# Gated scan: step products one step later, decays behind evictions, feed-forward passes spread differently over the scan steps

**Profile.** The page is one execution under the profiler, slowest core; times in us unless marked ns, Lnnn a source line. Parts: engine busy times, 40 slices in busy tenths (PEclk is TensorE's granted clock), DMA queues, the critical chain, the costliest instruction groups (busy, mean ns, idle before and its releaser), DMA issues.

```text
span 1110.4 us, 16059 instructions
## 1 busy us (share of the span) xinstructions
PE 1039.4 (94%) x6088; PEld 418.4 (38%) x6100; DVE 738.7 (67%) x1196; ACT 678.7 (61%) x1140; POOL 169.9 (15%) x119
## 2 busy tenths in 40 slices
PE   8899999989999999999999999999989979999998
PEld 5233333335433333333333334443334323334443
DVE  3688327346999999999999721226888898881110
ACT  4787525356188888888888773467566746624331
POOL 0222631006000000000000000000333332440000
PEclk9899999999999999999999999999999999999999
DMA  8000000038870320303000000000000000000000
GB/s 273 1 1 1 0 1 0 0 130 241 258 129 4 65 54 15 64 14 55 8 4 8 9 1 1 0 1 0 1 0 1 1 0 1 1 10 1 9 10 9
DMA packets 30243, 38.37 MB, mean 35 GB/s; under 512 B 7004, under 2 KB 21340, under 8 KB 29784
## 3 DMA queue, kind: packets, MB, share of 16 engines
q1 hardware_dynamic: 30168, 37.36, 13.2%
HBM read 23.23 MB, written 13.86 MB: 33 GB/s over the span
## 4 chain that ended last, share of the span: by engine, by line
PE 59%; DVE 13%; ACT 8%; issue 2%; another core or an unknown queue 1%; DVEq 0%; ACTq 0%
PE PS L1536 17%; PE PS L1059 9%; PE PS L1035 6%; DVE ffn L947 6%; ACT arena L1069 3%; PE PS L1521 2%; PE PS L937 2%; PE PS L1524 2%; PE PS L1547 2%; DVE PS L1084 2%; PE PS L1603 1%; PE PS L1101 1%; ACT arena L1075 1%; PE PS L1713 1%; PE PS L1002 1%
## 5 line engine op out<-in xcount | busy, mean ns | idle before, releaser
L1069 ACT ACTIVATE arena<-PS 128x384 f32<-128x384 f32 (+1 forms) x512 | 257.9, 546 | 81.4 <-PE PS L1035 68.8
L947 DVE CUSTOM_DVE_ANT_0 ffn<-PS,XP 128x1024 bf16<-128x1024 f32 x256 | 301.4, 1217 | 6.7 <-PE PS L937 5.0
L937 PE MATMUL PS<-arena 48*128 48x512 bf16 (+3 forms) x704 | 172.2, 323 | 5.6 <-DVE MX L947 5.5
L1035 PE MATMUL PS<-arena 50*128 50x512 bf16 (+3 forms) x640 | 169.1, 317 | 1.7 <-ACT arena L1069 1.7
L1059 PE MATMUL PS<-arena 128*32 128x256 f32 x2048 | 161.2, 390 | 1.4 <-ACT arena L1080 0.5
L1566 ACT ACTIVATE arena<-PS,w_scl 128x512 f32<-128x512 f32 x64 | 43.5, 687 | 136.5 <-PE PS L1536 136.3
L1536 PE MATMUL PS<-arena,w_h2T 128*128 128x512 f32 x256 | 116.0, 599 | 0.0
L1536 PE MATMUL PS<-arena,w_h1T 128*128 128x512 f32 x256 | 115.3, 594 | 0.4 <-DVE arena L1575 0.4
L1035 PEld LDWEIGHTS PS<-arena 50*128 50x128 bf16 x640 | 49.3, 93 | 101.2 <-ACT arena L1069 66.0
L1750 DVE TENSOR_TENSOR_SCAN arena<-arena 128x512 f32<-128x512 f32 x64 | 81.7, 1276 | 0.3
L1536 PEld LDWEIGHTS PS<-arena,w_h2T 128*128 128x128 f32 x256 | 48.8, 192 | 59.1 <-issue 56.6
(11 more groups left out here) (233 smaller groups left out, 1564.0 us busy)
## 6 DMA issues: line engine op xcount, KB each, us to landing
arena<-scr SPq DMA_DIRECT2D x64, 192.0 KB, 5.8
scr<-arena SPq DMA_DIRECT2D x16, 384.0 KB, 4.8
scr<-arena SPq DMA_DIRECT2D x16, 256.0 KB, 4.4
scr<-arena SPq DMA_DIRECT2D x16, 128.0 KB, 2.9
XP<-xT SPq DMA_DIRECT2D x1, 1024.0 KB, 4.9
w_h1T<-h1T SPq DMA_DIRECT2D x1, 1024.0 KB, 6.3
w_h2T<-h2T SPq DMA_DIRECT2D x1, 1024.0 KB, 8.0
out_xT<-XR SPq DMA_DIRECT2D x4, 256.0 KB, 2.2
```

What stands on the lines that cost most here:

```text
L937: mm = t.matmul(PS[:, bank, k0 - lo:k1 - lo], packed(m, g, v, slice(q * P, (q + 1) * P), KP), packed(m, g, 2 + v, slice(k0, k1), KP), star ...
L947: v.tensor_tensor_reduce(JUNK[:, u % 2, :], PS[:, bank:bank + 2, :].rearrange("p a b -> p (a b)"), STRIP[:, at:at + S], 1.0, -3.0e38, ALU. ...
L1035: mm = t.matmul(PS[:, score_bank(T, i), at:at + b_ - a_], packed(n, g, 2 + v, slice(kt * P, (kt + 1) * P), KP + MROWS), packed(n, g, v, sl ...
L1069: nc.scalar.activation(PT[:, T % 2, score_head(T, i), a0_:a1_], PS[:, score_bank(T, i), a0_:a1_], ACT.Exp).then_inc(s_free, 1)
```

**Timings so far.**

- median of three runs: 1113.6 us
- profiled execution, its own time: 1112.25 us
- its span: 1110.4 us
- TensorE matmul busy: 1039.4 us (94%)
- VectorE busy: 738.7 us (67%)
- ScalarE busy: 678.7 us (61%)
- mean granted TensorE clock: 0.994 of full speed
- first and last scan start: 760.5 and 983.9 us
- TensorE and VectorE busy, 760 to 985 us: 203.34 and 198.98 us of 225.00
- the same, 890 to 915 us: 20.46 and 24.69 us of 25.00
- TensorE idle ahead of the matmuls of steps 7, 25, 36, 50 that the change puts behind a tick: 1.04, 0.83, 0.89, 0.83 us

**Computes.**

```python
# feed-forward, hidden 512 (_ffn, used twice)
h = silu(x @ w1.T * s1) * (x @ w2.T * s2)
h = gelu(h @ h1.T * s3)
h = gelu(h @ h2.T * s4)
y = h @ w3.T * s5
# gated scan, 16 states per feature
proj = layer_norm(u) @ in_proj.T          # x, z, dt_raw, res, B, C, sg
xc = silu(causal_conv4(x) + conv_b);  dt = softplus(dt_raw);  A = -exp(A_log)
def step(h, t):
    h = exp(dt_t[..., None] * A) * h + dt_t[..., None] * B_t * xc_t[..., None]
    y_t = sum(h * C_t, axis=-1)
    s_t = mean(h * sigmoid(sg_t), axis=features)
y = group_norm(y + xc * D) * silu(z)
out = concat([y, s]) @ out_proj.T + res + u
```

**Modification.** For chunk 1 the step products move from behind step 13 to behind step 14; for chunk 2, from behind step 30 into step 31, after its scan. On ScalarE the first four decays of chunks 1 and 2 go behind the tick and the eviction of z of the following step. Step 14 takes the second tick that step 15 had; step 43 gets a tick, and the pause behind step 47 has one fewer. In steps 7, 25, 36 and 50 TensorE runs the tick ahead of the variance or group-mean matmul, not behind it. The number of ticks and all arithmetic stay.

```diff
@@ step_dve @@
             f1_dve(v, ups_from(u - 1), ticks_by(u - 1))
+            if u + 1 == 2 * DS:
+                m_steps_dve(v, 2)
             if u + 1 < NU and u + 1 != 3 * DS:
                 drive_dve(v, u + 1)
@@ the plan of ticks @@
-        SCAN_AT, PAUSE = 43, 3
-        IDLE_STEPS = (38, 39, 40, 41, 42, 43)
-        DOUBLE_STEPS = (3, 9, 15, 22, 26, 30, 34, 46)
+        SCAN_AT, PAUSE = 43, 2
+        IDLE_STEPS = (38, 39, 40, 41, 42)
+        DOUBLE_STEPS = (3, 9, 14, 22, 26, 30, 34, 46)
...
+        TICKS_LEAD = (7, 25, 36, 50)
@@ late_pe @@
                 step_pe(t, u)
+                if u in TICKS_LEAD:
+                    f1_pe(t, *ticks(u))
...
-                f1_pe(t, *ticks(u))
+                if u not in TICKS_LEAD:
+                    f1_pe(t, *ticks(u))
@@ late_act @@
                 if u == 12:
                     m_x_silu_act(a, 1)
                     m_softplus_act(a, 1)
-                    decay_act(a, 16)
                 if u == 13:
                     m_evict_z_act(a, 1)
+                    decay_act(a, 16)
...
                 if u == 29:
                     m_x_silu_act(a, 2)
                     m_softplus_act(a, 2)
-                    decay_act(a, 32)
                 if u == 30:
                     m_evict_z_act(a, 2)
+                    decay_act(a, 32)
@@ late_dve @@
-                if u == 13:
+                if u == 14:
                     m_steps_dve(v, 1)
...
-                if u == 30:
-                    m_steps_dve(v, 2)
```

**After the run.** The kernel now needs 0.58% less time.

The changed kernel takes 1106.82 us (1104.14 to 1108.22, five runs) against 1113.58 us before (five runs): ratio 0.9942, 95% interval 0.993 to 0.9954, so 6.8 us, or 0.6%, faster. The profiled execution took 1106.86 us, with a span of 1105.1 us, and a mean granted clock of 0.995.

The account below looks back on a forecast made before the run. TensorE was taken to bound most of the lock-step scan. The terms, 4.0 + 1.8 + 0.4 + 0.2 - 0.4 = 6.0 us off 1113.6, gave 1107.6 us, with a range of 1105.0 to 1111.0.

Parts of the forecast that it names:

- Step 14: Chunk 1's step products one step later: 4.7 us earlier on TensorE, 3.8 on VectorE; about 4.0 us should last.
- The leading ticks: Passes ahead of the variance matmuls hide TensorE's waits of 1.04 and 0.83 us behind ScalarE's squares: worth 1.8 us.
- step 50: Leading pass there: only 0.4 of its 0.83 us wait gained, as VectorE nearly fills the stretch that follows.
- the group mean: Leading pass ahead of the group-mean matmul: its 0.89 us wait is worth nothing, as VectorE has no gap behind it.
- Step 31: Drive product 1.2 us sooner, but decays behind a gelu with two more table loads start scan 32 later: 0.2 us left.
- Step 43: Pass there idles TensorE until the affine ends, 2 us lost; the shorter pause gives 1.6 back: net loss of 0.4.
- late decays: Slower case, about 1116 us, chance 0.03: chunk chain (including decays) behind step 43 slips, and VectorE sets steps after 15.

**Why the prediction was right, and which of its terms were not.**

The forecast was 1107.6 us, a sum of five terms worth 6.0 us; 1106.8 us were measured, 6.8 less than before. The main cause of the outcome is step 14, worth 4.9 us. The terms were mis-sized in both directions, and that they nearly cancel is luck. The stretches below are times between the starts of VectorE's scans of two steps, in one profiled execution of each kernel.

**Step 14, forecast 4.0 us, measured 4.9.** The reasoning was: VectorE waits 2.76 us for the softplus before it makes chunk 1's step products, and TensorE waits 3.43 us behind it for the drive product. That is the main cause: the stretch from scan 12 to scan 20 fell from 29.79 to 24.88 us, and to the same 24.88 with only the products and decays moved. Of these two it is the products: the decays started 10.14 us behind scan 12 before and 10.15 us after the change; no run moved one without the other. Moving only the second tick from step 15 to 14 gave 2.47 us. The forecast had the 4.7 us of TensorE right (3.43 of wait, and behind it 1.05 + 0.20 + 0.23 of slow clock, granted 0.74 from 815 to 821 us: 4.65, 0.58 and 0.61 us for rows that take 3.60, 0.38 and 0.38; 4.91 measured) and then took 0.7 off, since VectorE seemed to win only 3.8. It was wrong to: VectorE itself had then waited for TensorE, 1.54 us and 0.86 us (ahead of its rows at 820.88 and 824.22). Both waits are gone, and from scan 12 to scan 18 it won 4.96 us.

**The leading ticks, forecast 1.8 for steps 7 and 25 together, measured 1.32 + 1.09; forecast 0.4 for step 50, measured 1.11; forecast nothing for the group mean, measured 0.01 lost.** The reasoning was that a tick ahead of the variance matmul covers its wait for ScalarE's squares. It does: in the four kernels profiled without the leading ticks scan 7 to 9 took 6.56 to 6.58 us, in the four with them 5.25. Each wait that vanished was worth 0.26 to 0.28 us more than its bracket (1.04, 0.83, 0.83), so part of what a stop costs stands outside the idle time shown; 0.10 us of it is the variance matmul itself (1.12 us behind a wait, 1.02 without). For step 50 half was taken off because VectorE is nearly full from 955 us on; but just ahead of that VectorE had itself waited 1.63 us for TensorE's B product, and now waits 0.52, so all 1.11 us reached it.

**Step 31, forecast 0.2, measured -0.06.** The forecast had the drive product 1.2 us sooner and scan 32 later, as its decays stand behind a gelu and two more table loads. The second half came: scan 32 started 8.49 us behind scan 30, not 7.69. The first did not: the first step product took 1.63 us beside GpSimd's add, not 0.69, and the drive product came 0.07 us sooner. With that add held back the product took 0.69 us, but scan 32 came no sooner, since it waits for the decays. With these edits undone the scan was 0.10 us shorter, which shows that they bring nothing.

**Step 43, forecast a loss of 0.4, measured a loss of 1.6.** The mechanism was as forecast: the tick put there reads the normalized chunk and idles TensorE for 3.94 us. The term that was mis-sized is the credit of 1.6 us for the shorter pause. The tick taken out of the pause is the one put into step 43; TensorE had been busy throughout the pause, so no idle time left it. Between steps 43 and 48 it now idles 5.9 us (3.94, 0.34, 1.65) where it had idled 3.9 (1.92, 0.21, 0.34, 0.99, 0.43), and needs 29.71 us in place of 28.09. VectorE's 2.6 us of waiting at the end of the pause did go, but VectorE was 3.4 us late at scan 45 and 5.1 at scan 48, which now waits 1.76 us for its decays; at scan 51 it was still 1.6 us late (all counted from scan 43). The forecast had named late decays as a danger; here they cost nothing of their own, as TensorE's next B product waits for nothing. With step 43 idle again and the pause of three ticks, the kernel took 1104.47 us, and its scan was 1.57 us shorter than the changed kernel's.

So the sum came 0.8 us short: 0.9 too little at step 14, 0.7 too little at step 50, 0.6 too little at steps 7 and 25, and 1.5 too much at steps 31 and 43.

**What the forecast did not name:** an idle time that stays as it was can cost more after the change than before. With chunk 1's edits alone, the kernel gained 4.9 us at step 14 but only 3.3 us by its last scan, since TensorE then ran slow for a few us behind a wait at step 31 that had been there all along (1.67 us; 1.69 before). With the whole change, or with all of it but chunk 2's edits, the clock stayed up there. That 1.65 us was the difference is shown in the rows. What decides whether the clock falls behind such a wait stays open, and so does whether it is the same in every execution of a kernel: of ten runs with chunk 1's edits alone eight took 1109.3 to 1110.1 us and two 1107.7, and only one was profiled.

**What to carry to other kernels.**

Where an engine in the middle of a lock-step loop waits for a slow side chain, move its dependent work behind the next step's products, as long as that step needs none of it; one later position was worth 4.9 us here, and the filler work on TensorE needed no change. Put filler work only where its inputs are ready, and never count a shorter pause as a gain when the engine was busy in it: compare idle times, and the slow rows behind them. To compare two versions of such a kernel, difference the starts of a repeated instruction; that resolves 0.1 us where the whole times scatter by 2 or more.

**What the runs showed of the hardware.**

The same 1.7 us of TensorE idle at step 31 was followed by slow matmuls in three kernels (those with chunk 1's edits alone, or with only its tick moved, or only its products and decays: 13.41 us from scan 33 to 36, granted clock 0.90 over 868 to 885 us with chunk 1 alone) and by full-speed ones in the kernel before and in the full change less chunk 2's edits (11.76 and 11.77 us). Whether the clock fell from 2.4 to 1.2 GHz was thus not set by the length of that wait alone. The Trainium skill, "TensorE: Matmul & The Clock Gate", section "What's actually happening", says that the hardware's look at activity runs freely and does not start with the kernel, and the rows agree in so far as the same wait, elsewhere in time, gave either result; no run here tells this from other causes.

A VectorE `scalar_tensor_tensor` with both tensors in SBUF took 1.63 us in place of 0.69 when it was issued 0.18 us into a GpSimd `tensor_tensor` add on SBUF, and 0.69 us when that add was held back; it ended 0.54 us after the add's recorded end at 868.61, not far from its own 0.69 us, while the add took its usual 1.27 us. The Trainium skill, "SBUF — State Buffer", section "Who interferes with whom", says that a VectorE instruction with two SBUF inputs contends with a GpSimd instruction that reads SBUF, the one issued later standing still until the other ends; by that rule, the trace agrees.

Much of the scatter of whole times lies ahead of the scan, over instructions that no kernel here changes: in the eight profiled executions scan 0 started anywhere from 759.28 to 761.95 us, and 126.45 to 126.54 us were left behind scan 63.
